# Local attention of layer 2: which engine adds the two parts of a rotary product

**Trace summary.** The page is one execution under the profiler, slowest core; times in us unless marked ns, Lnnn a source line. Parts: engine busy times, 40 slices in busy tenths (PEclk is TensorE's granted clock), DMA queues, the critical chain, the costliest instruction groups (busy, mean ns, idle before and its releaser), DMA issues. The chain is left out here.

```text
span 9837.8 us, 154520 instructions
## 1 busy us (share of the span) xinstructions
PE 8183.8 (83%) x54586; PEld 5781.8 (59%) x54586; DVE 6622.6 (67%) x13044; ACT 5750.0 (58%) x10023; POOL 1404.2 (14%) x1289
## 2 busy tenths in 40 slices
PE   6788887998887888788889996488887888779985
PEld 5666665776663444444566774366665666557664
DVE  7999997775447989899822224577755666557763
ACT  6777776776336777777634333255544555347763
POOL 0000000000220000000011111144421344110001
PEclk8888888999998998889989997699999999889997
DMA  0000000000001211111200000000000000000000
GB/s 29 0 0 0 0 0 4 0 0 9 0 0 42 78 73 70 70 70 70 97 18 0 0 0 2 6 0 0 0 4 7 0 0 0 4 7 0 0 3 17
DMA packets 54615, 167.14 MB, mean 17 GB/s; under 512 B 8074, under 2 KB 31200, under 8 KB 37728
## 3 DMA queue, kind: packets, MB, share of 16 engines
q1 hardware_dynamic: 54496, 165.56, 4.8%
HBM read 157.13 MB, written 8.42 MB: 17 GB/s over the span
## 5 line engine op out<-in xcount | busy, mean ns | idle before, releaser
L1920 ACT ACTIVATE l1a_bond<-l1a_bond,l1a_pos 128x512 f32<-128x512 f32 x1024 | 654.3, 712 | 263.6 <-DVE l1a_bond L1661 261.0
L820 ACT ACTIVATE l1f_hT<-l1f_pH,l1f_b 128x512 f32<-128x512 f32 x512 | 351.8, 687 | 522.1 <-PE l1f_pH L768 513.2
L1661 DVE TENSOR_TENSOR l1a_bond<-l1a_a_bond,l1a_b_bond_in 128x2048 f32<-128x2048 f32 x256 | 585.5, 2287 | 33.1 <-DVE l1a_prod L1617 18.0
L395 DVE TENSOR_TENSOR_SCAN l0a_state<-l0a_decay,l0a_drive 128x1024 f32<-128x1024 f32 x256 | 584.2, 2282 | 34.0 <-ACT l0a_decay L581 34.0
L1665 DVE TENSOR_TENSOR l1a_dmg<-l1a_a_dmg,l1a_b_dmg 128x2048 f32<-128x2048 f32 x256 | 584.7, 2284 | 0.0
L1739 PEld LDWEIGHTS l1a_p<-l1a_prod,ident 128*128 128x128 f32 x4096 | 486.6, 198 | 156.2 <-issue 79.2
L2366 POOL TENSOR_TENSOR l2t_inv<-l2t_n,minus_half 128x16 f32<-128x16 f32 x128 | 420.0, 3281 | 1025.4 <-DVE l2t_n L2271 1025.2
L494 PE MATMUL l0a_pY<-l0a_prod,ident 128*128 128x256 f32 x2048 | 564.6, 426 | 1.1 <-DVE l0a_prod L400 1.1
L1739 PE MATMUL l1a_p<-l1a_prod,ident 128*128 128x128 f32 x4096 | 505.8, 284 | 60.4 <-DVE l1a_prod L1617 51.4
L776 PEld LDWEIGHTS l1f_pY<-l1f_w,l1f_hT 128*128 128x128 f32 x4096 | 496.0, 200 | 75.4 <-issue 38.3
L575 ACT ACTIVATE l0a_dta<-l0a_dt,l0a_floor,l0a_a_neg 128x255 f32<-128x255 f32 x1024 | 528.6, 591 | 3.6 <-DVEq L352 3.6
(11 more groups left out here) (472 smaller groups left out, 19641.9 us busy)
## 6 DMA issues: line engine op xcount, KB each, us to landing
l1a_window<-val_rows SPq DMA_DIRECT2D x128, 1024.0 KB, 4.6
val_rows<-l1a_val SPq DMA_DIRECT2D x32, 128.0 KB, 1.9
out<-rows SPq DMA_DIRECT2D x1, 4096.0 KB, 15.9
l1f_w<-L_ffn_W SPq DMA_DIRECT2D x1, 2048.0 KB
l2t_wqkv<-L_ffn_wqkv SPq DMA_DIRECT2D x2, 768.0 KB, 4.4
l0a_w_conv<-L_attn_conv_w SPq DMA_DIRECT2D x1, 1024.0 KB, 5.1
l0a_pick<-bc_pick SPq DMA_DIRECT2D x1, 1024.0 KB, 6.9
l0f_w<-L_ffn_w SPq DMA_DIRECT2D x1, 1024.0 KB, 7.0
```

The costliest lines, as they stand in the source:

```text
L395: chain.link(eng.tensor_tensor_scan(out=state[k][:, :, :].rearrange("p g s -> p (g s)"), data0=decay[k][:, :, :].rearrange("p g s -> p (g ...
L1661: eng.tensor_tensor(bond[b % RING][:, :, :, :], windows_of(a_bond, b), b_bond_in[:, half, :, :].unsqueeze(1).to_broadcast([P, BATCH, SEQS, ...
L1920: ins = eng.activation(bond[b % RING][:, j, :, :], bond[b % RING][:, j, :, :], ACT.Gelu, bias=pos[:, k:k + 1])
```

**Old kernel.**

| what | value |
|---|---|
| median of 3 runs | 9840.55 us |
| the profiled execution | 9839.38 us |
| its span | 9837.8 us |
| PE (TensorE) busy | 8183.8 us, 83% |
| DVE (VectorE) busy | 6622.6 us, 67% |
| ACT (ScalarE) busy | 5750.0 us, 58% |
| POOL (GpSimd) busy | 1404.2 us, 14% |
| 8000 to 8400 us, second pass of this stage: busy PE / DVE / ACT / POOL | 352.23 / 264.90 / 226.50 / 157.03 us |
| granted TensorE clock in that stretch | 1.00 |

**Reference program.**

```python
q = l2norm(q) * qs
k = l2norm(k) * ksc
...
q = q * cos * scale + rotate_half(q) * sin * scale
k = k * cos / scale + rotate_half(k) * sin / scale
...
sim = jnp.einsum('bhwid,bhwjd->bhwij', bq, bk)
...
attn = jax.nn.softmax(sim, axis=-1)
out = jnp.einsum('bhwij,bhwjd->bhwid', attn, bv)
```

**Change tried.** The sum of the direct and the rotated part moves from GpSimd to VectorE, right behind the direct product, linked to it by VectorE's own chain. GpSimd keeps the power alone. The two semaphores `parts_ready` and `sum_ready` go, and with them the wait of GpSimd for the parts and that of `normed` for the sum. Sizes, types and the order of all other instructions stay.

```diff
                     ins = eng.tensor_tensor(direct[t][:, :, :].rearrange("p a (h d) -> p a h d", h=H),
                                             raw[t][:, :, :].rearrange("p a (h d) -> p a h d", h=H),
                                             cos_f[:, t, :, :].unsqueeze(2).to_broadcast([P, 2, H, D]), ALU.mult)
-                    ins.then_inc(parts_ready, 1)
+                    chain.link(ins)
+                    chain.link(eng.tensor_tensor(direct[t][:, :, :], direct[t][:, :, :], rotated[t][:, :, :], ALU.add))
 
                 def normed(i, lane, t):
-                    eng.wait_ge(sum_ready, tile_no(i, lane, t))
                     eng.wait_ge(inv_ready, tile_no(i, lane, t))
...
                 def tile(i, lane, t):
                     eng.wait_ge(n2_ready, tile_no(i, lane, t))
                     eng.tensor_tensor(inv[t][:, :], n2[t][:, :], core.minus_half[:, 0:2 * H], ALU.pow).then_inc(inv_ready, 1)
-                    eng.wait_ge(parts_ready, tile_no(i, lane, t))
-                    eng.tensor_tensor(direct[t][:, :, :], direct[t][:, :, :], rotated[t][:, :, :], ALU.add)\
-                       .then_inc(sum_ready, 1)
```

More of the change, by code:

```diff
@@ L2147, in local_attn_stage @@
         FILLS = 6
-        (weights_in, tables_ready, fill_in_psum, fill_copied, n2_ready, inv_ready, parts_ready, sum_ready, qk_ready,
+        (weights_in, tables_ready, fill_in_psum, fill_copied, n2_ready, inv_ready, qk_ready,
          passed_in_psum, passed_copied, scores_in_psum, below_ready, prob_ready, o_in_psum, o_ready,
          y_added) = (S.sem(s) for s in (
-             "weights_in", "tables_ready", "fill_in_psum", "fill_copied", "n2_ready", "inv_ready", "parts_ready",
-             "sum_ready", "qk_ready", "passed_in_psum", "passed_copied", "scores_in_psum", "below_ready", "prob_ready",
+             "weights_in", "tables_ready", "fill_in_psum", "fill_copied", "n2_ready", "inv_ready", "qk_ready", "passed_in_psum", "passed_copied", "scores_in_psum", "below_ready", "prob_ready",
              "o_in_psum", "o_ready", "y_added"))
```

**After the run.** Slower: a run takes 2.1% more time than it did.

The changed kernel takes 10044.11 us (10037.57 to 10053.24, 4 runs) against 9839.69 us: ratio 1.0208, 95% interval 1.0190 to 1.0226, or 204 us slower. The direction was forecast, the size was not: 64 us had been expected, and the time lies outside the range.

A forecast was written before the change was run, and what follows sets the result against it. The stage was taken as a loop through all three engines, TensorE busy 352 of 400 us. The second tiles' delay, 64 x 1.0 = 64 us, gave 9905 us, range 9884 to 9924 us (8 times in 10).

The forecast's parts named there:

- the loss per pair: Second tile of each pair, at TensorE's scores: 1.25 - 0.31 = 0.94 us lost, rounded up to 1.0 us for handovers.
- TensorE's slack: Behind the scores and the mask: the 0.31 us for which TensorE's transposes at 8043.10 waited for ScalarE.
- the first tile's addition is free: Ahead of the first tile's maximum and subtraction: there is room, as ScalarE takes up that unit's exponential late.
- the second tile's is not: Ahead of the second tile's subtraction, which releases TensorE's next scores: no room, so the scores come 1.25 us later.
- the place counts far more than VectorE's total: VectorE's own account nearly even, 1.35 us wait removed against 1.25 us added per tile, but they lie in different places.
- removing VectorE's wait for GpSimd gains nothing: Ahead of the norm product: the 1.35 us per tile removed turns into a longer wait for TensorE's outputs.

**Why the prediction had the place right and the size wrong.**

**The main cause.** The addition moved to VectorE delays the scores of one unit in each pair of tiles. TensorE stands idle for 1.35 or about 1.8 us there, in turn, and behind nearly every such gap its granted clock falls from 1.00 to 0.50, mostly for three to four us, sometimes for about 10 us. Of the 204 us, about 129 are the clock: with spare matmuls in the gap, and the scores just as late, the clock stays at 1.00 in the stage and the kernel takes 9915.48 instead of 10044.11 us. The other 76 us, from 9839.83 to 9915.48 us, are the delay and what comes with it: in the profiled runs 67 us when the stage ends, and 10 us behind it.

**The step that failed.** The prediction said that the loss per pair is the addition less TensorE's slack, 1.25 - 0.31 = 0.94 us, rounded to 1.0, and that 64 of these make 64 us. This sum took every TensorE instruction behind the gap at the duration that it had before, with the clock at 1.00. It had no term for the clock. The rows that it used showed the stage at 1.00 with TensorE busy for 352 of 400 us. But the trace of before did hold such a gap, once at the start of each pass, where TensorE waited 1.35 us for a subtraction of this same line of the program:

```profile
6421.24 1.22 PE L2406 MATMUL l2t_pS<-l2t_kT,l2t_qT 64*128 64x128 f32 x8 [1.35 <-DVE l2t_prob L2314]
```

The clock behind it, in a window of 1 us:

```profile
6422.00:6423.00 1.00, 1.00 (x10) 0.78 (x8) 0.96 (x4) 0.00 (x0) 0.50 (x1) 0.50 0.00 0
```

Those scores took 1.22 us against 0.71 us for the same eight matmuls at full clock, at 8041.75. So there was a sign of the missing term ahead of the change. The range of 9884 to 9924 us left no room for such a term; the kernel with the gap filled, at 9915.48 us, lies inside it.

The Trainium skill has a rule on this, on the page "TensorE: Matmul & The Clock Gate", in the section "Part 1: The HAM clock gate": the gate has two states, 1.2 and 2.4 GHz, and recent activity of the engine chooses between them. The trace agrees on the states: of the windows of 1 us around the gap at 8124, only the two in which the clock changes show something else than 1.00 and 0.50 (0.88 and 0.91). The Trainium skill says on the same page, in the section "A second HAM failure mode: psum-queue depth-cycling", that an engine which idles briefly between groups of matmuls can swing between the two; the pairs with a mean clock of 0.94 and 0.84 hold such swings, as TensorE's idle gaps of 1.35 and 1.8 us there are followed by 0.50 and then by 1.00 again.

**What held.**
- That the first tile's addition is free and the second tile's is not. With only the first tile's sum on VectorE the kernel took 9847.70 us (1.0007, 0.9998 to 1.0017); with only the second tile's, 10066.40 us.
- That the place counts far more than VectorE's total. With both additions behind the subtraction, in the norm step, the kernel took 9859.09 us, although VectorE did the same 128 additions. The 19 us that remain are clear of zero; 8 us of them are there when the stage ends.
- That removing VectorE's wait for GpSimd gains nothing. With only the first tile's sum on VectorE that wait fell from 151.3 to 99.2 us, and the kernel did not get faster. In the changed kernel the wait is gone, and VectorE's wait for TensorE ahead of the reciprocals rose from 343.7 to 494.2 us; with the gap filled, so at full clock, it was 406.5 us.

**What was a little off, and right in part by luck.** The prediction put the loss per pair at 1.25 us of addition less 0.31 us of slack, 0.94 us. With the gap filled, so at full clock, the transposes came 0.95 us late in every other pair, but both terms were too small: the scores came 1.43 us late, and the slack behind them was 0.48 us. The scores are later than 1.25 us because VectorE's next instruction, the update of l2f_rows, waits another 0.25 us for the linked addition to finish. It starts 1.47 us behind the start of the addition, where it had started 1.14 us behind that of the unlinked direct product. That makes the subtraction 1.60 us late, and 0.17 us of it did not reach the scores, which before the change had TensorE's transposes ahead of them. The slack is larger because in the trace of before TensorE started the transposes 1.35 us behind the scores, after a wait for ScalarE, and with the gap filled 0.88 us behind them, without one. The two errors cancel. In the pairs between, VectorE stands idle for 0.32 us more, the scores come 1.91 us late and the transposes 1.42 us, which the prediction did not have. The pairs take 28.9 and 29.3 us in turn against 28.0 us, so the mean price is 1.1 us a pair and not 1.0: with the gap filled the last transposes of the stage start 67 us later than before, where 64 us had been forecast.

**What stays open.** Of the 76 us, about 10 arise behind the stage, in stages that no kernel here touches. What holds VectorE back for 0.32 us in every other pair is not shown. Why the clock falls behind most gaps and not behind all, and why moving only the second tile's sum costs 22 us more than moving both, was not tried.

**What to carry to other kernels.**

When an edit makes TensorE wait longer in a stage that runs at full clock, the wait is only the first part of its price: look for matmuls behind it that may then run at half speed, and put that into the range. Ask of each moved instruction what the engine's next release is for, and put the instruction behind that release; here a few places in VectorE's order were worth 185 us with the same work. An engine's wait that vanishes is no gain if the engine's next wait takes it up.

**What the runs showed of the hardware that was not expected.**

- A gap of 1.35 us ahead of the scores is enough to be followed by the half clock, and is not always. In the kernel with only the second tile's sum on VectorE, the pair with a gap of 1.35 us at 8079.56 kept 1.00 and took 28.91 us, and the one with a gap of 1.35 us at 8141.74 ran at 0.85 and took 33.20 us. Two pairs with gaps of 1.68 us, at 8175.19 and 8108.73, took 29.17 us at 1.00 and 33.26 us at 0.85. So the length of the gap does not decide it here. That kernel does half of the additions of the changed one and is 22 us slower, so the loss does not follow the amount of VectorE's work.
- More work made the kernel faster: spare matmuls that keep TensorE busy for 82.1 us in all took 129 us off.
- Stages behind the changed one moved too. From the last transposes of this stage to the end of the profiled span it is 1400.7 us before and 1415.5 us after, 1414.6 us with only the first tile's sum moved, and 1410.6 to 1414.2 us in the other three kernels. The first two windows of 140 us behind the stage had granted clocks of 0.83 and 0.94 before, and 0.79 and 0.90 after; with only the first tile's sum moved they had 0.80 and 0.90. So 10 to 15 us of difference arise in stages that were not edited. A lower clock goes with them; that it is their cause is not shown.
